# Reordering the start of a retention and mixture-of-experts layer: loads, one rotation, and two small groups of products

**Trace summary.** How to read it: one execution, slowest core, us unless ns; L and a number is a source line. 1 busy time by engine, 2 the same in 40 slices (tenths; PEclk the granted TensorE clock), 3 DMA queues, 4 the chain that set the end, 5 groups by cost and what they waited for, 6 DMA issues and landing times.

```text
span 790.7 us, 16813 instructions
## 1 busy us (share of the span) xinstructions
PE 735.1 (93%) x5407; PEld 656.6 (83%) x5407; DVE 536.1 (68%) x1394; ACT 348.2 (44%) x723; POOL 480.1 (61%) x534
## 2 busy tenths in 40 slices
PE   4899999999999999996599999999999999999970
PEld 3788888888888888775589999999999999999960
DVE  7567778887878787887495664746556475663681
ACT  3443444444434444542153444435344353545582
POOL 4457778787878777766465434455444365544655
PEclk9999999999999999998599999999999999999995
DMA  7314442222212222411405242353523335222871
GB/s 221 129 36 90 105 96 68 68 67 64 62 54 58 62 67 60 129 60 55 174 15 164 40 141 47 52 160 54 141 40 112 80 53 159 41 39 43 238 246 62
DMA packets 56307, 72.10 MB, mean 91 GB/s; under 512 B 7870, under 2 KB 47550, under 8 KB 54336
## 3 DMA queue, kind: packets, MB, share of 16 engines
q1 hardware_dynamic: 41792, 53.60, 21.9%
q0 software_dynamic: 14464, 17.87, 12.9%
HBM read 49.24 MB, written 22.22 MB: 90 GB/s over the span
## 4 chain that ended last, share of the span: by engine, by line
PE 82%; DVE 5%; POOL 4%; issue 3%; DMA 3%; ACT 2%; SPq 0%; POOLq 0%; DVEq 0%; ACTq 0%
PE ps_h L1344 7%; PE ps_h L1345 7%; PE ps_h L1346 7%; PE ps_out L1344 7%; PE ps_out L1346 7%; PE ps_out L1345 7%; PE ps_o L565 6%; PE ps_mix L541 4%; PE ps_mix L543 3%; PE ps_mix L542 3%; PE ps_mix L681 2%; PE ps_t L598 2%; PE ps_o L571 2%; PE ps_y L541 2%; PE ps_y L543 2%
## 5 line engine op out<-in xcount | busy, mean ns | idle before, releaser
L1578 POOL DMA_INDIRECT acc_rows<-rows_out,acc_at_u x56 | 91.9, 1641 | 141.7 <-ACT rows_out L1309 128.9
L1285 ACT ACTIVATE hidden<-ps_h,b_all 128x512 f32<-128x512 f32 x128 | 87.4, 685 | 135.6 <-PE ps_h L1346 110.3
L1346 PE MATMUL ps_out<-w_hi,h_lo 128*128 128x256 f32 x512 | 144.2, 282 | 0.0
L1345 PE MATMUL ps_out<-w_lo,h_hi 128*128 128x256 f32 x512 | 144.2, 282 | 0.0
L1344 PE MATMUL ps_out<-w_hi,h_hi 128*128 128x256 f32 x512 | 143.9, 281 | 0.0
L1429 DVE CAST h_hi<-hidden 128x512 fp32r<-128x512 f32 x112 | 50.3, 449 | 113.7 <-ACT hidden L1285 113.2
L1344 PE MATMUL ps_h<-xg_hi,w_hi 128*128 128x512 f32 x256 | 103.4, 404 | 1.4 <-DVE xg_lo L1421 1.4
L1431 DVE TENSOR_TENSOR h_lo<-hidden,h_hi 128x512 fp32r<-128x512 f32 x128 | 89.1, 696 | 19.0 <-ACT hidden L1285 15.2
L1344 PEld LDWEIGHTS ps_out<-w_hi,h_hi 128*128 128x128 f32 x512 | 96.9, 189 | 5.8 <-DVE h_lo L1431 0.4
L1345 PE MATMUL ps_h<-xg_lo,w_hi 128*128 128x512 f32 x256 | 101.4, 396 | 0.0
L1345 PEld LDWEIGHTS ps_out<-w_lo,h_hi 128*128 128x128 f32 x512 | 96.8, 189 | 5.1
(11 more groups left out here) (212 smaller groups left out, 1720.3 us busy)
## 6 DMA issues: line engine op xcount, KB each, us to landing
landing<-in_w1T SPq DMA_DIRECT2D x7, 1024.0 KB
landing<-in_w SPq DMA_DIRECT2D x7, 1024.0 KB
xt_raw<-in_xT SPq DMA_DIRECT2D x32, 128.0 KB, 4.9
x_tok<-in_xk SPq DMA_DIRECT2D x32, 128.0 KB, 2.2
x_again<-in_xT SPq DMA_DIRECT2D x32, 128.0 KB
acc_rows<-x SPq DMA_DIRECT2D x32, 128.0 KB
x_rows<-x SPq DMA_DIRECT2D x32, 128.0 KB
acc_all<-acc_rows SPq DMA_DIRECT2D x8, 512.0 KB, 9.5
```

Of the source, the lines that this page charges most:

```text
L1285: act.activation(hidden[:, k % 2, :], ps_h[k % 2][:, :], ACT.Relu, bias=bias).then_inc(s["relu_done"], 1)
L1345: pe.matmul(out_, a_hi, b_lo, start=False, stop=False, skip_group_check=True)
L1346: return pe.matmul(out_, a_lo, b_hi, start=False, stop=last, skip_group_check=True)
L1578: pool.indirect_dma_start(acc_rows, bass.IndirectOffsetOnAxis(ap=acc_at_u[:, par, m:m + 1], axis=0), rows_out[:, par, m, :], None, compute ...
```

**Starting point.**

| | before |
|---|---|
| time, median of 3 runs | 792.78 us |
| profiled execution | 792.5 us, span 790.7 us |
| TensorE busy | 735.1 us (93%) |
| VectorE busy | 536.1 us (68%) |
| GpSimd busy | 480.1 us (61%) |
| ScalarE busy | 348.2 us (44%) |
| chain that ended last | PE 82%, DVE 5%, POOL 4%, issue 3%, DMA 3%, ACT 2% |

**Task.**

```python
qkv = hidden_states @ w_qkv.T                      # q, k: 256 wide, v: 512 wide
q, k = _xpos(q, k)                                 # x * cos + rot(x) * sin
dm = where(t >= s, decay[h] ** (t - s), 0)         # per head
out = einsum('bhts,bhsv->bhtv', (q @ k.T) * scale * dm, v)
normed = (out - out.mean(-1)) / sqrt(out.var(-1) + 1e-5)
y = silu(hidden_states @ w_gated.T) * normed @ w_proj.T
x = layernorm(x + y)
logits = x @ gate_w.T                              # top 2 of 8 experts, capacity 1024
x = layernorm(x + experts(x))                      # relu(x @ fc1.T) @ fc2, weighted
```

**Patch.** The weight columns of queries and keys are issued ahead of the first chunk's columns. The decay values and the table of decays go through ScalarE's DMA queue, the table behind ScalarE's first split of weights. The projection weights and the second chunk's columns are issued behind the fades. VectorE rotates the first chunk right behind the centring, ahead of the split of the value weights and of some small setup. TensorE makes the mean's products behind the first chunk's transposes (they stood ahead of the value projection), and turns the second half of the projection weights behind the second chunk's projection of queries and keys (it stood ahead of it).

```diff
--- before.py
+++ after.py
@@ -360,17 +360,16 @@
                 for t, row in ((cos_t, 0), (sin_t, 1)):
                     sp.dma_start(t[:, c, :], rope[row][:, c, :]).then_inc(rope_in[c], 16)
 
-            sp.dma_start(dpow[:, 0:1], decay).then_inc(s["decay_in"], 16)
+            def load_weights(j):
+                sp.dma_start(w_raw[:, :, col[j]], wT[:, :, col[j]]).then_inc(w_in[j], 16)
+
+            load_weights(0)
             load_columns(Chunk(0, 0))
-            for j in (0, 1, 2):
-                sp.dma_start(w_raw[:, :, col[j]], wT[:, :, col[j]]).then_inc(w_in[j], 16)
+            load_weights(1)
+            load_weights(2)
             sp.dma_start(const[:, :], consts).then_inc(s["const_in"], 16)
             sp.dma_start(gw[:, :, :], gwT).then_inc(s["gw_in"], 16)
             load_rope(0)
-            sp.wait_ge(s["drow_ready"], 1)
-            sp.dma_start(decay_rows, drow[:, :]).then_inc(s["decay_in"], 16)
-            sp.dma_start(wp_raw, wpT).then_inc(w_in[3], 16)
-            load_columns(Chunk(0, 1))
             sp.wait_ge(s["decay_in"], 32)
 
             rows = decay_rows.tensor
@@ -378,7 +377,8 @@
             for j in range(4):
                 sp.dma_start(fade_q[DK * j:DK * j + DK, :, :],
                              bass.AP(rows, 512 * j + 128, [[0, DK], [2048, 2], [1, P]])).then_inc(s["fades_in"], 16)
-            for c in range(2, NC):
+            sp.dma_start(wp_raw, wpT).then_inc(w_in[3], 16)
+            for c in range(1, NC):
                 load_columns(Chunk(0, c))
             for c in range(1, NC):
                 load_rope(c)
@@ -451,8 +451,11 @@
                 act.wait_ge(s["gate_pe"], k + 2)
                 act.activation(wp_rows[:, k, :], ps_y[:, :], ACT.Copy).then_inc(s["gate_act"], 1)
 
+            act.dma_start(dpow[:, 0:1], decay).then_inc(s["decay_in"], 16)
             split_x(Chunk(0, 0))
             split_weights(0)
+            act.wait_ge(s["drow_ready"], 1)
+            act.dma_start(decay_rows, drow[:, :]).then_inc(s["decay_in"], 16)
             split_weights(2)
             act.wait_ge(s["centred"], 1)
             split_weights(1)
@@ -610,14 +613,14 @@
                 m0, m1, m2, m3 = (Chunk(b, c, lag) for lag in range(4))
                 if m0.live:
 
-                    if isinstance(m0.n, int) and m0.n == 1:
-                        pe.wait_ge(s["gate_act"], 1)
-                        turn_proj(1)
                     pe.wait_ge(s["xlo_done"], m0.n + 1)
                     need(pe, s["rotated"], 2 * m0.n)
                     need(pe, s["count_done"], m0.n - 3)
                     weights_ready(m0, 0)
                     project(ps_qk[:, :], m0, 0).then_inc(s["qk_done"], 1)
+                    if isinstance(m0.n, int) and m0.n == 1:
+                        pe.wait_ge(s["gate_act"], 1)
+                        turn_proj(1)
                 if m1.live:
                     product(m1)
                 if m0.live:
@@ -630,13 +633,8 @@
                     need(pe, s["v_out"], m0.n)
                     weights_ready(m0, 1)
                     if isinstance(m0.n, int) and m0.n == 0:
-                        for k in ("const_in", "gw_in"):
-                            pe.wait_ge(s[k], 16)
+                        pe.wait_ge(s["const_in"], 16)
                         pe.wait_ge(s["small_set"], 3)
-                        pe.wait_ge(s["fixed"], 1)
-                        for k in range(KD):
-                            o = pe.matmul(ps_y[:, 480:480 + E], mean_of[:, :], gw[:, k, :], start=k == 0, stop=k == KD - 1)
-                        o.then_inc(s["gate_pe"], 1)
                     project(ps_v, m0, 2 * D).then_inc(s["v_done"], 1)
                     pe.wait_ge(s["qk_sum"], m0.n + 1)
                     need(pe, s["glo_done"], m0.n - 1)
@@ -644,6 +642,12 @@
                     for i in range(4):
                         o = pe.transpose(ps_t[:, P * i:P * i + P], qk[:, m0.par, P * i:P * i + P], ident)
                     o.then_inc(s["t_done"], 1)
+                if isinstance(m0.n, int) and m0.n == 0:
+                    pe.wait_ge(s["gw_in"], 16)
+                    pe.wait_ge(s["fixed"], 1)
+                    for k in range(KD):
+                        o = pe.matmul(ps_y[:, 480:480 + E], mean_of[:, :], gw[:, k, :], start=k == 0, stop=k == KD - 1)
+                    o.then_inc(s["gate_pe"], 1)
                 if m3.live:
                     pe.wait_ge(s["hot_done"], m3.n + 1)
                     pe.wait_ge(s["rotated"], 2 * m0.n + 2)
@@ -766,21 +770,7 @@
             for k in range(KD):
                 o = dve.tensor_tensor(wv[k], wv[k], vmean[:, k, :].unsqueeze(2).to_broadcast([P, NH, DV]), ALU.subtract)
             o.then_inc(s["centred"], 1)
-            dve.wait_ge(s["const_in"], 16)
-            dve.tensor_copy(before_b[:, :], before).then_inc(s["fixed"], 1)
-            chain(dve.tensor_scalar(count[:, 0:E], iota8[:, 0, :], float(CAP), None, ALU.mult))
-            chain(dve.tensor_scalar(count[:, E:2 * E], iota8[:, 1, :], -float(CAP), -float(SLOTS + CAP - 1), ALU.mult,
-                                    ALU.add))
-            chain(dve.tensor_scalar(limit[:, :], count[:, :], float(CAP), None, ALU.add))
             dve.wait_ge(s["centred"], 1)
-            split_weights(1)
-            dve.wait_ge(s["small_set"], 3)
-
-            def gt_low(m):
-                dve.wait_ge(s["ghi_done"], m.n + 1)
-                dve.tensor_tensor(gt_lo[:, :, :].rearrange("p k t -> p (k t)"), ps_t[:, :],
-                                  gt_hi[:, :, :].bitcast(F32).rearrange("p k t -> p (k t)"), ALU.subtract)\
-                   .then_inc(s["glo_done"], 1)
 
             def rotate(m, first):
 
@@ -792,6 +782,22 @@
                 pairs = [t.rearrange("p (f two) -> p f two", two=2)
                          for t in (rot_b[:, :], ps_qk[:, :], sin_t[:, m.c, :])]
                 dve.tensor_tensor(pairs[0], pairs[1][:, :, ::-1], pairs[2], ALU.mult).then_inc(s["rotated"], 1)
+
+            rotate(Chunk(0, 0), True)
+            split_weights(1)
+            dve.wait_ge(s["const_in"], 16)
+            dve.tensor_copy(before_b[:, :], before).then_inc(s["fixed"], 1)
+            chain(dve.tensor_scalar(count[:, 0:E], iota8[:, 0, :], float(CAP), None, ALU.mult))
+            chain(dve.tensor_scalar(count[:, E:2 * E], iota8[:, 1, :], -float(CAP), -float(SLOTS + CAP - 1), ALU.mult,
+                                    ALU.add))
+            chain(dve.tensor_scalar(limit[:, :], count[:, :], float(CAP), None, ALU.add))
+            dve.wait_ge(s["small_set"], 3)
+
+            def gt_low(m):
+                dve.wait_ge(s["ghi_done"], m.n + 1)
+                dve.tensor_tensor(gt_lo[:, :, :].rearrange("p k t -> p (k t)"), ps_t[:, :],
+                                  gt_hi[:, :, :].bitcast(F32).rearrange("p k t -> p (k t)"), ALU.subtract)\
+                   .then_inc(s["glo_done"], 1)
 
             def setup(n):
 
@@ -922,7 +928,7 @@
                 m0, m1, m2, m3, m4 = (Chunk(b, c, lag) for lag in range(5))
                 if m2.live:
                     gt_low(m2)
-                if m0.live:
+                if m0.live and not (isinstance(m0.n, int) and m0.n == 0):
                     rotate(m0, isinstance(b, int) and b == 0)
                 if isinstance(m0.n, int):
                     setup(m0.n)
```

**Effect.** Run time stayed within half a per cent, up by 0.23%.

The changed kernel takes 794.62 us against 792.62 us of the kernel before on the same chip: a ratio of 1.0023, 95% interval 1.0015 to 1.0031. It is 2.0 us slower. The profiled execution took 794.43 us with a span of 792.6 us (790.7 before).

What follows compares the result with a forecast made beforehand. The prediction took TensorE to bound the attention phase, the change acting through when the second chunk's products begin. It summed 792.78 us less 1.05 us to 791.7 us, range 790.1 to 793.3.

Steps and rivals of the forecast that it cites:

- the sum: Whole kernel: 792.78 us less 1.05 us for earlier first score products gives 791.7 us.
- Weights, rotation and mean's products: Kernel start: value weights' split ends near 15.9 us, value's products begin near 16.0 instead of 17.15, transposes 1.1 us earlier.
- at about 17.5 us: SyncE's queue at the start: the second chunk's columns, now following the fades, come at about 17.5 us.
- strongest way to a slower kernel: Before the gate's activation: columns land after 19 us, ScalarE stands in order, everything behind shifts, 794.0 us; slower 0.09.
- The turn to the second chunk: Gap 22.14 to 24.28: query/key projection fills it, turn (0.66 us) follows; first 16 score products near 24.6 instead of 25.67.
- can add or take a microsecond: Granted clock, at its lower level at the start and again near 36 us: can add or take a microsecond.
- What is won there should be carried to the end: Attention phase: TensorE almost without pause once the second chunk runs, so an earlier start of its products (1.05 us) lasts.

**Why the prediction was wrong.**

The prediction was 791.7 us (790.1 to 793.3), a gain of about 1 us; measured was 794.62 us, a loss of 2.0 us (ratio 1.0023, interval 1.0015 to 1.0031).

The main cause: the change put the second chunk's columns behind the decay fades and the projection weights in SyncE's queue. They landed at 19.38 us. ScalarE, which takes its instructions in order, had their split ahead of the first chunk's gate activation and stood idle 7.31 us in front of it. TensorE, waiting for ScalarE's copy, paused 2.51 us and then ran at a granted clock of 0.56 and 0.59, its lower level (1.2 of 2.4 GHz) for most of 22 to 26 us. With that one load issued early again and all the rest of the change kept, the kernel took 792.00 us against 792.10 before the change on the same chip, a ratio of 0.9995 (0.9983 to 1.0008). The late issue of the projection weights and these columns alone, put into the kernel before, cost 5.9 us (797.97 against 792.10).

So the step that failed is the landing of these columns, put at about 17.5 us and measured at 19.38, together with the wait of ScalarE behind it, which the sum put at nothing.

Point by point:

- *Weights, rotation and mean's products.* Forecast: the value weights' split would end near 15.9 us, the value's products begin near 16.0, the transposes come 1.1 us earlier. Measured: the split ended at 14.61 us, the products began at 16.37 (17.14 before) and the transposes at 18.88 (19.84 before), 0.96 us earlier. The gain of 1.1 us at the transposes was right; on the way to it two misses met. Centring ended 2.76 us earlier instead of 0.4 (10.98 against 13.74), because VectorE's 128x512 subtractions took 1.29 us where they had taken 3.45; but the gate's products, which stand ahead of the value's on TensorE, began 0.33 us later (13.67 against 13.34), behind GpSimd's split of the gate's weights.
- *The columns "at about 17.5 us".* This is the term that was mis-sized, by 1.9 us: 19.38. Two things were too hopeful. The decay table, on ScalarE's queue, still took 4.85 us from issue to landing (5.73 to 10.59 us, about 1.5 us sooner than before instead of 2; on SyncE's queue it had taken about 5.8), and the queue, with the fades at its head, moved only 164 and 143 GB/s from 12 to 16 us, where the weights had moved at 301 to 361 from 4 to 10 us. The same two windows of the kernel before had 139 and 165 GB/s, so the slow pace of the fades could be read there. How the 1.9 us divide between the two no run shows. The Trainium skill, in "DMA: Bandwidth & Descriptors", section "Queues, rings and completion order", says that SyncE's and ScalarE's queues are rings on the same 16 DMA engines; the 4.85 us agree with a queue that is not a way of its own past the others' traffic.
- *What hangs on the columns.* The prediction named exactly this mechanism as its strongest way to a slower kernel (columns after 19 us, ScalarE standing in order, 794.0 us) and gave slower a chance of 0.09. The sum did not ask how late was too late. In the changed kernel ScalarE's copy of the values began 2.22 us behind the landing (19.38 to 21.60), since split, table load and gate's activation stand between, and TensorE had run out of products at 19.83 us. So, as an estimate from these rows, a landing at the forecast 17.5 us would already have left a pause of about 0.6 us instead of 2.51. With the columns left late and only their split moved, on ScalarE behind the copies and on VectorE behind the copy of the fades, the pause shrank to 0.58 us and the kernel took 792.14 us (ratio 1.0001).
- *The turn to the second chunk.* Forecast: the second chunk's projection fills the gap in which TensorE stood, and the second turn follows it. This was right wherever the clock held: from the products behind ScalarE's copy of the values to the first score-times-value products it took 3.34 us in the kernel with the split moved (18.91 to 22.25) and 3.38 with the pause filled (22.64 to 26.02), where it had taken 4.68 before the change (20.83 to 25.51). In the changed kernel itself the slow clock made it 4.80 (22.34 to 27.14).
- *The clock, "can add or take a microsecond".* It was most of the loss. With ten extra products, whose result is never read, in the pause (1.10 us of it was left), and ScalarE's wait of 7.51 us still there, the clock stayed at 1.00, the first score-times-value products started at 26.02 us instead of 27.14 (25.51 before the change), and the kernel took 791.32 us (ratio 0.9995). So in these two executions 1.12 of the 1.63 us lost at this place go with the clock. The Trainium skill, "TensorE: Matmul & The Clock Gate", section "HAM oscillation — how this bites in real kernels", describes the pattern of a wait for a transfer that leaves the products behind it slow; the 0.56 behind the 2.51 us agree.
- *"What is won there should be carried to the end".* This step would have failed even with the columns early. That kernel began its first score-times-value products at 21.97 us, 3.54 us ahead of the kernel before, and its second at 37.81, only 0.38 ahead. (Two later kernels with the same instructions up to there began them at 22.54 and 23.73 us, so 1.8 to 3.5 us is the fairer figure for what was won there.) TensorE paused 2.42 us, since ScalarE stood 4.76 us at the split of the next sequence's columns, landed at 25.75 us, and then the clock was 0.50 to 0.66 from 30 to 38 us. With that split moved behind the copies as well the pause was 1.23 us, the distance between the two starts 12.68 us instead of 15.84, and the kernel took 790.73 us (ratio 0.9978, interval 0.9965 to 0.9992); with the pause filled by twelve such extra products instead, 788.37 us (0.9947, interval 0.9929 to 0.9965) and the distance was 12.43 us. So the larger part of the win was lost to the clock. What stood at the second start was carried: the changed kernel was 1.68 us late there (39.87 against 38.19) and 1.54 us late near the end of the phase (323.76 against 322.22).

What stays open: at the turn to the experts the changed kernel's profile loses about 1 us more (its first output products start at 398.61 us instead of 395.99), of which part is regained by the end, where the span is 1.9 us longer. The last windows with the lower clock, of before and then of changed:

```profile
392.00:394.00 2.00, 2.00 (x8) 1.58 (x7) 0.00 (x0) 0.58 (x1) 0.00 (x0) 0.67 0.04 10
```

```profile
396.00:398.00 2.00, 2.00 (x7) 1.57 (x6) 0.59 (x2) 0.69 (x1) 0.00 (x0) 0.57 0.00 0
```

The clock came back about 4 us later there. From the row near the end of the phase to the first output products it took 74.85 us (323.76 to 398.61), before the change 73.77 (322.22 to 395.99), and with the split of the second chunk's columns moved back 74.08 (323.06 to 397.14). No run isolates this; whether it belongs to the change or to the one execution that was profiled isn't known.

**What to carry to other kernels.**

When a load is moved back in a queue, find the instruction that takes its data, and then what stands behind that instruction on the same in-order engine: the deadline is set by the most urgent of those, and moving the consumer back (792.14 us) works as well as moving the load forward (792.00 us). Price a pause of TensorE with the slow stretch behind it, and look at the next pause before counting a win as carried: here, in one execution, 3.54 us won at one chunk were 0.38 at the next, until the second pause was filled or shortened.

**What the runs showed of the hardware that was not expected.**

- Products that do nothing useful paid for themselves: twelve, 3.01 us long, in a pause of 2.42 us moved the kernel from a ratio of 0.9995 to 0.9947, about 3.8 us (0.0048 of 792), because granted clock stayed at 1.00 instead of 0.50 to 0.66 over 30 to 38 us. They even held the next useful ones back, which began at 30.30 us although ScalarE's copy for them had ended at 29.55.
- Pauses of very different length had the clock fall behind them: 2.51 us in the changed kernel (to 0.56 at once), and 1.23 us in the kernel with the next split moved, where it was 0.78 from 32 to 34 us and 0.50 from 34 to 36. Behind the 1.10 us left of the pause in the kernel with the first pause filled it stayed at 1.00 from 22 to 26 us.
- The granted clock reads 1.00 from 8 to 20 us in the kernel before, while its 128x512 products start every 0.43 us; at 1.00 later they start every 0.23 us, and at 0.50 every 0.43. In the first stretch of a profile the pace of like products tells more than that column. The moment at which this pace first rises differs between executions of the same start: 16.94, about 17.5 and 19.37 us in the three kernels with the columns early.
- VectorE's 128x512 subtractions for the centring took 3.45 us in the two profiles in which GpSimd's split of the gate's weights began at most 0.2 us behind them (10.47 against 10.29 in the kernel before; 9.79 against 9.77 with the second pause filled), and 1.29 us in the six in which it began 0.9 us or more behind them. No run isolates this.
